# Start of the first layer and linear attention in a twelve-stage perceiver program: PE work ahead of the context's landing, regrouped loads, linear attention by halves

**Profile.** The page is one execution under the profiler, slowest core; times in us unless marked ns, Lnnn a source line. Parts: engine busy times, 40 slices in busy tenths (PEclk is TensorE's granted clock), DMA queues, the critical chain, the costliest instruction groups (busy, mean ns, idle before and its releaser), DMA issues.

```text
span 961.4 us, 18537 instructions
## 1 busy us (share of the span) xinstructions
PE 832.7 (87%) x6813; PEld 528.4 (55%) x6828; DVE 648.6 (67%) x1767; ACT 345.9 (36%) x894; POOL 271.2 (28%) x354
## 2 busy tenths in 40 slices
PE   5876977559787989985899899999998999988997
PEld 3533853245555456763475566666664665744764
DVE  4686137979787674436786877777776877866544
ACT  3100536946125422222283122222226843722021
POOL 2011745753540335330371000000005734610000
PEclk9996897979999899998999999999998999989999
DMA  9512420000000402201001111111111000000200
GB/s 374 212 39 99 139 76 1 2 2 1 1 2 16 160 25 78 91 31 36 1 3 34 34 34 40 41 33 41 37 37 35 4 3 1 3 0 1 71 5 22
DMA packets 24749, 44.82 MB, mean 47 GB/s; under 512 B 2944, under 2 KB 20096, under 8 KB 23648
## 3 DMA queue, kind: packets, MB, share of 16 engines
q1 hardware_dynamic: 22688, 39.72, 12.1%
q0 software_dynamic: 1984, 4.07, 1.4%
HBM read 34.66 MB, written 9.11 MB: 46 GB/s over the span
## 4 chain that ended last, share of the span: by engine, by line
PE 64%; DVE 16%; POOL 5%; ACT 4%; issue 4%; DVEq 3%; DMA 2%; SPq 1%; ACTq 0%; POOLq 0%
PE ps L314 57%; PE ps L1561 2%; POOL work L1400 2%; PE ps L1760 2%; DMA rsb<-in_rows 1%; PE ps L286 1%; DVE stats L258 1%; PE ps L298 1%; POOL big L1387 1%; POOL rstd L280 1%; DVE e L2299 1%; DVE work L1689 1%; DVE et L2141 1%; DVE moments L261 1%; SPq L935 1%
## 5 line engine op out<-in xcount | busy, mean ns | idle before, releaser
L314 PE MATMUL ps<-xnt,slots 128*128 128x512 f32 x488 | 235.0, 611 | 2.1 <-DVE k L2550 1.0
L314 PEld LDWEIGHTS ps<-slots,big 128*128 128x128 f32 (+1 forms) x1152 | 145.3, 189 | 55.5 <-issue 38.9
L314 PE MATMUL ps<-slots,big 128*128 128x128 f32 (+1 forms) x1152 | 150.0, 276 | 8.3 <-DVE big L2432 4.1
L280 POOL TENSOR_TENSOR rstd<-variance,minus_half 128x4 f32<-128x4 f32 x28 | 28.7, 1025 | 364.9 <-DVE variance L267 357.1
L314 PEld LDWEIGHTS ps<-xnt,slots 128*128 128x128 f32 x488 | 86.9, 196 | 77.4 <-issue 71.0
L2223 ACT ACTIVATE work<-ps 128x512 f32<-128x512 f32 x72 | 43.0, 598 | 146.6 <-PE ps L314 146.5
L286 PE MATMUL ps<-cbs 128*128 128x512 bf16 (+1 forms) x245 | 66.9, 395 | 28.3 <-DVEq L1228 11.7
L1254 DVE SCALAR_TENSOR_TENSOR x<-ps,gcol,x 128x128 f32<-128x128 f32 x288 | 81.1, 344 | 6.6
L2432 DVE TENSOR_TENSOR big<-work,ps 128x512 f32<-128x512 f32 x72 | 49.5, 688 | 45.7 <-ACT work L2223 45.4
L314 PE MATMUL ps<-big,work 64*128 64x128 f32 (+2 forms) x320 | 55.6, 442 | 14.2 <-DVE et L2141 4.5
L286 PEld LDWEIGHTS ps<-cbs 128*128 128x128 bf16 x260 | 26.4, 110 | 60.0 <-DVE variance L267 13.7
(11 more groups left out here) (369 smaller groups left out, 1512.0 us busy)
## 6 DMA issues: line engine op xcount, KB each, us to landing
slots<-in_l2f SPq DMA_DIRECT2D x36, 192.0 KB, 2.3
slots<-in_l1f SPq DMA_DIRECT2D x8, 768.0 KB, 4.3
slots<-in_l0f SPq DMA_DIRECT2D x8, 514.0 KB, 3.9
slots<-in_l3f SPq DMA_DIRECT2D x17, 192.0 KB, 2.4
wsb<-in_weights SPq DMA_DIRECT2D x1, 2660.0 KB, 20.8
made<-slots SPq DMA_DIRECT2D x2, 1024.0 KB, 26.3
rows<-xn SPq DMA_DIRECT2D x4, 512.0 KB, 6.3
et<-made SPq DMA_DIRECT2D x16, 128.0 KB, 2.4
```

Of the source, the lines that this page charges most:

```text
L280: pool.tensor_tensor(rstd[:, 4 * h:4 * h + 4], variance[:, 4 * h:4 * h + 4], minus_half[:, 4 * h:4 * h + 4], ALU.pow).then_inc(rstd_ready, 1)
L314: return pe.matmul(o, lhs, rhs, start=start, stop=stop)
```

**Starting point.**

| | before |
|---|---|
| time, median of 3 | 966.35 us (964.35 to 967.04) |
| profiled execution: time, span | 963.27 us, 961.4 us |
| granted TensorE clock, mean of the profiled execution | 0.945 |
| busy in the span: PE, DVE, ACT, POOL | 87%, 67%, 36%, 28% |
| chain that ended last: PE, DVE | 64%, 16% |
| the chain's longest piece in the first 64 us | DMA rsb<-in_rows, 13.56 us from 4.68 us |
| granted clock 7.5 to 14 us, 19 to 27 us, 34 to 45 us, 45 to 60 us | 1.00, 0.79, 1.00, 1.00 |
| loads moved 7.5 to 27 us | 412 to 424 GB/s |

**Task.**

```python
def _L0_xattn_ref(ix, iother, W, b):
    ex = einsum('bld,ed->ble', ix, W) + b
    eother = einsum('bld,ed->ble', iother, W) + b
    attn = softmax(einsum('bld,bmd->blm', ex, eother))
    return einsum('blm,bmd->bld', attn, iother)

def _L0_attn_ref(x, ...):                      # mask unused
    q = elu(x @ Wq.T + bq) + 1.0               # b, s, heads, 8
    k = elu(x @ Wk.T + bk) + 1.0
    v = x @ Wv.T + bv
    kv = einsum('nshd,nshm->nhmd', k, v)
    z = 1.0 / einsum('nlhd,nhd->nlh', q, k.sum(axis=1) + 1e-6)
    ctx = einsum('nlhd,nhmd,nlh->nlhm', q, kv, z)
    hs = ctx @ Wd.T + bd + x
    return normalized(hs, 1e-12) * gamma + beta

x = x + _L0_xattn_ref(_layernorm(x), ctx_1024, L0_xattn_W, L0_xattn_b)
x = x + _L0_attn_ref(_layernorm(x), ...)
```

**Modification.** Loads: the identity matrix (`ident`) is loaded by itself ahead of the context, the bf16 constants ahead of the context's rows and on a semaphore of their own (`bf_loaded`). The conversion of the constants waits for that load and `const_loaded`, no longer for the rows' load; the linear attention waits for the latter. PE: after DVE has set `cbs` to zero, it runs 20 matmuls on it before it waits for the context. ACT: one small activation at its start makes the negated bias of the queries. Linear attention: projections, elu + 1, sums over keys, division and output projection go by halves; ACT makes the queries' max(., 0) and exp(min(., 0)) from PSUM, and DVE adds the two; the counts of idle matmuls change, and they write bank 5 where banks 6 and 7 hold queries.

```diff
--- before.py
+++ after.py
@@ -235,6 +235,8 @@
         const_loaded = sem("const_loaded")
         bias_loaded = sem("bias_loaded")
         other_loaded = sem("other_loaded")
+        bf_loaded = sem("bf_loaded")
+        warm_set = sem("warm_set")
         ctxr_loaded = sem("ctxr_loaded")
         x_loaded = sem("x_loaded")
         ctx_loaded = sem("ctx_loaded")
@@ -344,7 +346,7 @@
         def pe_keys(pe, n, stage):
 
             wq, _, wk, _, wv, _ = CROSS[n]
-            pe.wait_ge(w_loaded[stage], 16)
+            pe.wait_ge(w_loaded[stage], 16 if n else 32)
             for c in range(4):
                 mm(pe, bank(c), w(wk), ctxc[:, 512 * c:512 * c + 512]).then_inc(kproj, 1)
             if stage == 9:
@@ -360,12 +362,15 @@
 
         def pe_project(pe, n, stage, m, norm=None, pauses=None):
             if stage == 0:
+                pe.wait_ge(warm_set, 1)
+                pe_idle_work(pe, 20)
                 pe.wait_ge(ctx_loaded, 16)
                 pe_keys(pe, n, stage)
-                pe.wait_ge(const_loaded, 16)
             elif stage == 9:
                 pe_keys(pe, n, stage)
             pe_turn(pe, m, xn, norm, pauses)
+            if stage == 0:
+                pe.wait_ge(const_loaded, 16)
             pe.wait_ge(k_ready, 4 * n + 4)
             for h in range(2):
                 pe.wait_ge(xnt_ready, 2 * m + h + 1)
@@ -445,7 +450,8 @@
         def dve_xs(dve, n, norm):
             dve_norm(dve, norm, x, xn, 1e-5)
             if not n:
-                dve.wait_ge(other_loaded, 48)
+                dve.wait_ge(kproj, 1)
+                dve.wait_ge(bf_loaded, 16)
                 dve.wait_ge(const_loaded, 16)
                 dve.tensor_copy(cbs[:, :], work[:, 0:B_COLUMNS])
             top, total, inverse = small[:, 0, 0:8], small[:, 1, 0:8], small[:, 2, 0:8]
@@ -476,6 +482,7 @@
         la_q = sem("la_q")
         la_kv = sem("la_kv")
         la_neg = sem("la_neg")
+        la_pos = sem("la_pos")
         la_exp = sem("la_exp")
         la_feat = sem("la_feat")
         la_sum = sem("la_sum")
@@ -485,6 +492,7 @@
         la_turn = sem("la_turn")
         la_cols = sem("la_cols")
         la_out = sem("la_out")
+        bq_less = sb("bq_less", [128, 1])
         KV = D + 1
         KVH = D + H
         vone = work[:, 0:T * KV].rearrange("p (t c) -> p t c", c=KV)
@@ -496,26 +504,23 @@
             pe.wait_ge(w_loaded[stage], 16)
             for h in range(2):
                 pe.wait_ge(xnt_ready, 2 * m + h + 1)
-                mm(pe, bank(4 + h), w("l0a_wq"), xnt[:, 512 * h:512 * h + 512]).then_inc(la_q, 1)
-            for t in range(T):
-                last = mm(pe, bank(t // 2)[:, 256 * (t % 2):256 * (t % 2) + 256], xnt[:, 128 * t:128 * t + 128],
-                          w("l0a_wkv"))
-                if t % 2:
-                    last.then_inc(la_kv, 1)
-            pe_idle_work(pe, 9)
+                for t in range(4 * h, 4 * h + 4):
+                    last = mm(pe, bank(t // 2)[:, 256 * (t % 2):256 * (t % 2) + 256], xnt[:, 128 * t:128 * t + 128],
+                              w("l0a_wkv"))
+                last.then_inc(la_kv, 1)
+                mm(pe, bank(6 + h), w("l0a_wq"), xnt[:, 512 * h:512 * h + 512]).then_inc(la_q, 1)
+            pe_idle_work(pe, 4, at=5)
             pe.wait_ge(la_feat, 1)
-            pe_idle_work(pe, 3)
-            pe.wait_ge(la_neg, 2)
-            pe_idle_work(pe, 4)
-            pe.wait_ge(la_feat, 2)
-            pe_idle_work(pe, 4)
-            pe.wait_ge(la_feat, 3)
-            for b in range(B):
-                p = 64 * (b % 2)
-                t = b // 2
-                last = mm(pe, bank(3 * (b % 2) + t // 3)[:, KV * (t % 3):KV * (t % 3) + KV], kfeat[p:p + 64, t, :],
-                          vone[p:p + 64, t, :])
+            pe_idle_work(pe, 2, at=5)
+            for h in range(2):
+                pe.wait_ge(la_feat, h + 2)
+                for b in range(8 * h, 8 * h + 8):
+                    p = 64 * (b % 2)
+                    t = b // 2
+                    last = mm(pe, bank(3 * (b % 2) + t // 3)[:, KV * (t % 3):KV * (t % 3) + KV], kfeat[p:p + 64, t, :],
+                              vone[p:p + 64, t, :])
             last.then_inc(la_sum, 1)
+            pe.wait_ge(la_pos, 2)
             pe_idle_work(pe, 12)
             pe.wait_ge(la_kvm, 1)
             for b in range(B):
@@ -524,8 +529,9 @@
                           kvm[:, T * (b % 2) + t, :])
             last.then_inc(la_ctx, 1)
             pe_idle_work(pe, 7)
-            pe.wait_ge(la_div, 1)
             for t in range(T):
+                if t % 4 == 0:
+                    pe.wait_ge(la_div, t // 4 + 1)
                 last = pe.transpose(bank(6 + t // 4)[:, t % 4 * 128:t % 4 * 128 + 128], xi[:, t, :], cst("ident"))
                 if t % 4 == 3:
                     last.then_inc(la_turn, 1)
@@ -534,14 +540,28 @@
                     pe.wait_ge(la_cols, t // 4 + 1)
                 last = mm(pe, bank(3 + t // 4)[:, t % 4 * 128:t % 4 * 128 + 128], at[:, 128 * t:128 * t + 128],
                           w("l0a_wd"))
-            last.then_inc(la_out, 1)
+                if t % 4 == 3:
+                    last.then_inc(la_out, 1)
 
         def act_la(act, m):
             act_turn(act, m)
-            act.wait_ge(la_neg, 1)
-            act.activation(e[:, 0:N], e[:, 0:N], ACT.Exp).then_inc(la_exp, 1)
-            act.wait_ge(la_neg, 2)
-            act.activation(et[:, 0:N], et[:, 0:N], ACT.Exp).then_inc(la_exp, 1)
+            def query(h):
+                c = slice(512 * h, 512 * h + 512)
+                act.wait_ge(la_q, h + 1)
+                act.activation(e[:, c], bank(6 + h), ACT.Relu, scale=-1.0, bias=bq_less[:, :])
+                act.activation(q[:, c], bank(6 + h), ACT.Relu, bias=bias("l0a_bq"))
+                act.drain()
+                act.activation(e[:, c], e[:, c], ACT.Exp, scale=-1.0).then_inc(la_pos, 1)
+
+            def key(h):
+                c = slice(512 * h, 512 * h + 512)
+                act.wait_ge(la_neg, h + 1)
+                act.activation(et[:, c], et[:, c], ACT.Exp).then_inc(la_exp, 1)
+
+            key(0)
+            query(0)
+            key(1)
+            query(1)
             for h in range(2):
                 act.wait_ge(la_turn, h + 1)
                 act.copy(at[:, 512 * h:512 * h + 512], bank(6 + h)).then_inc(la_cols, 1)
@@ -549,26 +569,27 @@
         def dve_la(dve, norm):
             dve_norm(dve, norm, x, xn, 1e-5)
 
-            dve.wait_ge(la_q, 2)
-            dve.tensor_scalar(e[:, 0:N], ps[:, 4:6, :].rearrange("p b c -> p (b c)"), bias("l0a_bq"), 0.0,
-                              ALU.add, ALU.min).then_inc(la_neg, 1)
-            dve.tensor_scalar(q[:, :], ps[:, 4:6, :].rearrange("p b c -> p (b c)"), bias("l0a_bq"), 0.0,
-                              ALU.add, ALU.max)
-
-            dve.wait_ge(la_kv, 4)
             kv = banks(0, 4, 256)
-            krow = rows_of(row("l0a_bkv")[:, 0:128])
-            vrow = rows_of(row("l0a_bkv")[:, 128:256])
-            dve.tensor_tensor(kfeat, kv[:, :, 0:128], krow, ALU.add)
+            krow = rows_of(row("l0a_bkv")[:, 0:128], 4)
+            vrow = rows_of(row("l0a_bkv")[:, 128:256], 4)
             dve.memset(vone[:, :, 128:129], 1.0)
-            dve.tensor_tensor(vone[:, :, 0:128], kv[:, :, 128:256], vrow, ALU.add).then_inc(la_feat, 1)
-            dve.drain()
-            dve.tensor_scalar(et[:, 0:N], big[:, 0:N], 0.0, None, ALU.min).then_inc(la_neg, 1)
-            dve.wait_ge(la_exp, 1)
-            dve.tensor_tensor(q[:, :], q[:, :], e[:, 0:N], ALU.add).then_inc(la_feat, 1)
-            dve.wait_ge(la_exp, 2)
-            dve.scalar_tensor_tensor(big[:, 0:N], big[:, 0:N], 0.0, et[:, 0:N], ALU.max,
-                                     ALU.add).then_inc(la_feat, 1)
+            for h in range(2):
+                a = 4 * h
+                dve.wait_ge(la_kv, h + 1)
+                dve.tensor_tensor(kfeat[:, a:a + 4, :], kv[:, a:a + 4, 0:128], krow, ALU.add)
+                dve.drain()
+                dve.tensor_scalar(et[:, 512 * h:512 * h + 512], big[:, 512 * h:512 * h + 512], 0.0, None,
+                                  ALU.min).then_inc(la_neg, 1)
+                last = dve.tensor_tensor(vone[:, a:a + 4, 0:128], kv[:, a:a + 4, 128:256], vrow, ALU.add)
+            last.then_inc(la_feat, 1)
+            for h in range(2):
+                c = slice(512 * h, 512 * h + 512)
+                dve.wait_ge(la_exp, h + 1)
+                dve.scalar_tensor_tensor(big[:, c], big[:, c], 0.0, et[:, c], ALU.max, ALU.add).then_inc(la_feat, 1)
+            for h in range(2):
+                c = slice(512 * h, 512 * h + 512)
+                dve.wait_ge(la_pos, h + 1)
+                dve.tensor_tensor(q[:, c], q[:, c], e[:, c], ALU.add)
 
             dve.wait_ge(la_sum, 1)
             for g in range(6):
@@ -591,12 +612,14 @@
                 src = bank(t // 3)[:, KVH * (t % 3):KVH * (t % 3) + 128].rearrange("p (h d) -> p h d", d=HD)
```

(17 more changed lines are left out.)

**Effect.** Change in run time: -0.94%.

| | before | after |
|---|---|---|
| time, median | 965.5 us (964.35 to 967.04, 4 runs) | 955.17 us (954.99 to 955.56, 4 runs) |
| ratio, 95% interval | | 0.9906 (0.9884 to 0.9928) |
| profiled execution: time, span | 963.27, 961.4 us | 954.99, 953.2 us |
| statistics behind the first stage start | 27.85 us | 24.63 us |
| statistics behind the linear attention start | 60.30 us | 52.01 us |

The change makes the kernel faster, by 7.0 to 11.2 us. The first stage ends 3.2 us earlier and the linear attention takes another 5.1 us less. Behind 62 us the two executions run the same work. The lead, read where POOL makes 1/sqrt of the variances (`rstd`), is 7.1 us at 145 us, 8.0 at 212, 6.1 at 312, 5.9 at 718, 6.9 at 844, and at the end of the spans it is 8.2 us.

The account below looks back on a forecast made before the run. Nothing was taken as bound by an engine's bandwidth: the first 60 us are one chain of waits that later stages follow. 3.0 + 3.9 + 0.9 = 7.8 us off 966.35 gave 958.5 us, range 954.5 to 962.5.

Parts of the forecast that it names:

- the 3.0 us forecast for it: First stage: scores 2 us earlier and conversion off the chain, so the first reduction starts near 15.9 instead of 18.9 us.
- savings in the first 60 us reach the end: Whole kernel: the first 60 us are one chain of waits, later stages only follow; 7.8 us saved in all.
- keys first and by halves are worth 3.9 us up to the sums over keys: Linear attention: the last sum over keys at about 42.8 instead of 46.7 us, 3.9 us less.
- the turn and the last addition by halves are worth 0.9 us: Linear attention after the division: turn starts a half earlier, addition at 59.0 us cut in two; 0.9 us more.
- the conversion leaves the chain: First stage: bf16 constants land at about 13.4 instead of 15.6 us, so their conversion no longer holds DVE until 18.96 us.
- 20 matmuls ahead bring the rise of the clock forward: First stage, PE: the context's eight passes take about 3.7 instead of 5.99 us, scores come 2 us earlier.
- the first reduction starts at 15.9 us: First stage, DVE: the first reduction starts near 15.9 instead of 18.9 us, 3.0 us saved.
- The rival, a clock that costs 10 us further on: Later stages: granted clock (mean 0.945) falls by 0.015, costing about 10 us, time 969 us; chance of slower 0.04.

Follow-up runs that it names:

- PE's rests filled: Nine matmuls on constants added in PE's two idle gaps, against the kernel with the identity's load behind the context; ratio to before 0.9912, median 952.17 us.

**Why the prediction was right, and where one step was off.**

The time was forecast at 958.5 us, within 954.5 to 962.5, and measured at 955.17 us; 7.8 us were forecast to go. The medians fell by 10.3 us, the interval of the ratio gives 7.0 to 11.2 us, and 8.3 us had gone by 60 us in the trace (the statistics behind the linear attention start at 52.01 instead of 60.30 us). The main cause of the measured gain is the linear attention by halves, with the queries' work on ACT. With that alone changed in the kernel before, the statistics behind it started at 55.26 instead of 60.30 us and the ratio was 0.9919 (0.9898 to 0.9941). With the first stage alone changed, the ratio was 0.9996 (0.9974 to 1.0017), so of the 3.0 us forecast for it at most 2.5 us would show in the time, and none is shown.

- **That savings in the first 60 us reach the end.** This held in the traces of before and after: the lead was 8.3 us at 62 us, moved between 5.9 and 8.0 us behind, and was 8.2 us at the span's end. Other single executions did not keep to it, though their instructions behind 62 us are the same. With the conversion's wait for the rows put back, the lead over the kernel before grew from 2.3 to 9.1 us; with the identity's load moved behind the context, it shrank from 7.7 to 4.7 us. So one trace does not show to within some microseconds what a saving is worth at the end. The granted clock differs behind 62 us too: in 60 to 80 us it was 0.93 before and 0.74 after, in 80 to 104 us 0.56 and 0.72. That it is what moves the lead is not shown.
- **That keys first and by halves are worth 3.9 us up to the sums over keys.** Right. PE's sums started 16.8 us after the first stage's statistics before and 12.8 us after, 4.0 us less. The five passes of DVE over 1,024 columns, from 39.10 to 44.66 us, had stood between PE's projections and its sums. Now DVE begins on the first four tiles at 32.40 us, while PE projects the rest until 35.8 us; the queries' two passes over PSUM, which held DVE from 35.64 to 38.11 us, are ACT's (before, DVE was done with them 0.98 us before PE's keys and values were there, so taking them off DVE matters because keys now come first; this is argued and was not run by itself); the addition for the queries runs beside the sums, and the sums of the first half start before the second half of the features is made.
- **That the turn and the last addition by halves are worth 0.9 us.** Right: 1.1 us. From the start of the sums to the last addition's start there were 14.34 us and are 13.22 us.
- **That the conversion leaves the chain.** Right. DVE waited 8.0 us for the rows' load before; now the constants' own load lands at 14.4 us, and behind the conversion DVE waits 1.85 us for PE. The load was forecast at 13.4 us; the 1.0 us cost nothing, and with the identity's load behind the context it did land at 13.4 us. With the wait for the rows put back in the kernel after, the first reduction came at 21.25 instead of 17.11 us and the ratio to before went from 0.9906 to 0.9947 (the intervals touch).
- **That 20 matmuls ahead bring the rise of the clock forward.** Right by the durations. The eight passes took 3.70 instead of 5.99 us, and without the 20 they took 6.37 us and the first stage ended 2.4 us later. The profile's row of the granted clock reads 1.00 from the start in both kernels and so does not show this rise; that the passes first came 0.85 us apart and then 0.43 us, a factor of two, is what shows it. The 20 themselves took 5.99, 6.75, 6.82, 6.96 and 6.98 us in five profiles, so the rise comes at different times; the Trainium skill, page "TensorE: Matmul & The Clock Gate", Part 1, calls this rise at the start run-variable, and these profiles agree.
- **That the first reduction starts at 15.9 us.** Wrong: 17.11 us, 1.8 us saved instead of 3.0. The term left out was the small load of the identity ahead of the context. The context landed at 9.0 instead of 7.6 us, so of the 2.3 us that the passes gained only 0.9 us was left at their end; the other 0.9 us came from the conversion. With the identity behind the context it landed near 7.7 us, and the reduction started at 16.24 us, 0.9 us earlier. The last 0.3 us goes with the 20 matmuls, which kept PE until 8.27 us there, some 0.5 us past the landing. The later landing, 1.3 us, is more than the later issue (0.46 us) and 64 KB at 420 GB/s (0.15 us, worked out) together. Between 5 and 6 us the loads moved 131 GB/s in the kernel after and 385 GB/s before; over all eight profiles it was 131 to 270 GB/s in the four with that load ahead, and 385 to 418 GB/s in the four without. Each partition gets 512 bytes of that load. The Trainium skill, page "DMA: Bandwidth & Descriptors", Specifications, gives 512 bytes as the least transfer for full rate. That does not tell the two kernels apart: a load of 64 KB of the weights, also 512 bytes a partition, stands ahead of the context in both, and no run has a larger or smaller one. What in the identity's load lowers the rate was not separated.
- **What made up for it, and was not in the sum.** The first stage ended 3.2 us earlier, as if the 3.0 had been right, because 1.4 us came from the granted clock: it was at 0.50 from about 22.5 to 25.9 us before, and 1.00 after. No run shows that the change brings this part, so as far as is known it is luck. With the first stage alone changed it ran the same way up to 21.5 us and then the clock fell, with 1.5 us instead of 3.2 us of lead at the stage's end; with the identity's load moved, the clock fell as well, behind the same rest of 1.35 us of PE. Without the early matmuls it held there and fell at 31 us. Neither early work nor the length of that rest alone explains it, and what does stays open; each kernel has one trace, so how often it falls in the others' executions is not known either.

The forecast total was right partly since a term of 1.2 us too much and a term of 1.4 us not seen cancelled, and that was luck. The rival, a clock that costs 10 us further on, did not come: the mean granted clock was 0.945 before and 0.951 after.

**What to carry to other kernels.**

Where one engine makes several full-width passes between two of another's stages, start on the half that is ready, order the work so that what the next stage needs comes first, and give the passes that read PSUM anyway to an idle engine; that was worth 5.1 of 32.4 us here, all of it together, the parts not being separated. Account for every load put ahead of one that a stage waits for by what it does to the landing, not by its bytes: 64 KB made the context land 1.3 us later. A few microseconds gained beside a drop of the granted clock can come or go with the drop, so look for the clock in the windows before a gain is put down to an instruction, and see where the profiled execution lies among the timed ones: two of those used here were the fastest, and one the slowest, of their five.

**What the runs showed of the hardware.**

The granted clock fell to 0.50 in the first 60 us of six of the eight profiles, each time for about 3.4 us: from 22.5 us (before), 22.8 (linear attention alone), 21.6 (first stage alone), 20.2 (identity's load moved), 23.5 and 33.8 (conversion late) and 31.2 us (no early matmuls). The kernel after and the one with PE's rests filled had none there. One such drop cost the first stage 1.0 to 1.5 us and the linear attention 0.9 us.

Matmuls on zeros brought PE to the fast pace before the data came: with 20 of them ahead the eight context passes took 3.70 us (3.60 us with the identity's load moved), without them 5.99 to 6.37 us.
